# A gate stage with ScalarE seeding the hidden layer's row product and another order of work around the residual, the counts and the logits

**Profile.** The page is one execution under the profiler, slowest core; times in us unless marked ns, Lnnn a source line. Parts: engine busy times, 40 slices in busy tenths (PEclk is TensorE's granted clock), DMA queues, the critical chain, the costliest instruction groups (busy, mean ns, idle before and its releaser), DMA issues. The chain is left out here.

```text
span 1150.5 us, 34218 instructions
## 1 busy us (share of the span) xinstructions
PE 939.3 (82%) x12773; PEld 661.5 (57%) x12774; DVE 746.7 (65%) x2246; ACT 555.7 (48%) x1120; POOL 450.3 (39%) x579
## 2 busy tenths in 40 slices
PE   8899898898885399999498897938898887527995
PEld 4466566566563388888344445737555553216884
DVE  3568776676744455555468886963587778754664
ACT  1466563564442154444267774243464444315663
POOL 1001314314426344444347761002035544564776
PEclk6799997998897699999789998966999998758998
DMA  2011102116201221111233424022211116011110
GB/s 88 20 39 47 48 29 57 48 30 195 73 16 42 78 82 55 57 52 58 66 91 84 93 38 159 5 90 92 62 52 58 57 58 194 10 47 45 51 55 21
DMA packets 122117, 73.15 MB, mean 64 GB/s; under 512 B 63363, under 2 KB 108521, under 8 KB 121600
## 3 DMA queue, kind: packets, MB, share of 16 engines
q1 hardware_dynamic: 113648, 57.80, 18.4%
q0 software_dynamic: 6656, 12.70, 3.2%
q10 hardware_dynamic: 1680, 0.80, 0.2%
HBM read 42.69 MB, written 27.51 MB: 61 GB/s over the span
## 5 line engine op out<-in xcount | busy, mean ns | idle before, releaser
L593 POOL DMA_INDIRECT regions_b<-a_xo,a_seat x64 | 65.7, 1026 | 173.5 <-DVE a_seat L891 156.4
L1154 ACT ACTIVATE bx_h<-bx_up,bx_cur 128x128 f32<-128x128 f32 x288 | 82.1, 369 | 104.3 <-PE bx_up L1125 98.1
L701 ACT ACTIVATE a_at<-a_scores 128x1024 f32<-128x1024 f32 x64 | 65.7, 1026 | 108.9 <-PE a_scores L463 104.7
L1083 POOL DMA_INDIRECT chosen_b<-bx_ys,bx_to x72 | 74.2, 1030 | 97.8 <-DVE bx_ys L1197 69.0
L1125 PE MATMUL bx_up<-bx_xT,bx_cur 128*128 128x128 f32 x576 | 82.3, 287 | 5.9 <-DVE bx_cur L1170 4.2
L1107 PE MATMUL bx_down<-bk_w,bx_h 128*128 x576 | 82.0, 285 | 1.0 <-ACT bx_h L1154 1.0
L1125 PEld LDWEIGHTS bx_up<-bx_xT,bx_cur 128*128 128x128 f32 x576 | 71.2, 194 | 15.7 <-DVE bx_cur L1170 10.2
L458 PE MATMUL a_scores<-a_rk,a_kx 32*128 32x128 f32 (+3 forms) x1024 | 67.1, 306 | 11.3 <-issue 6.2
L458 PEld LDWEIGHTS a_scores<-a_rk,a_kx 32*128 32x128 f32 x1024 | 50.6, 200 | 44.0 <-issue 34.7
L1107 PEld LDWEIGHTS bx_down<-bk_w,bx_h 128*128 128x128 f32 x576 | 69.8, 191 | 4.9 <-issue 1.8
L463 PE MATMUL a_scores<-a_rk,a_kx 32*128 32x32 f32 (+3 forms) x1024 | 63.4, 286 | 11.0 <-issue 10.6
(11 more groups left out here) (443 smaller groups left out, 2463.2 us busy)
## 6 DMA issues: line engine op xcount, KB each, us to landing
bx_xs<-regions_b SPq DMA_DIRECT2D x72, 65.0 KB, 1.8
bk_w<-in_b_w SPq DMA_DIRECT2D x16, 256.0 KB
space<-in_d_w SPq DMA_DIRECT2D x16, 256.0 KB, 5.1
c_part<-chosen_b SPq DMA_DIRECT2D x15, 256.0 KB
dx_xs<-regions_d SPq DMA_DIRECT2D x40, 65.0 KB, 1.7
a_xp<-in_a_xT SPq DMA_DIRECT2D x8, 256.0 KB
a_xr<-in_x SPq DMA_DIRECT2D x8, 256.0 KB
lion_values<-a_vt SPq DMA_DIRECT2D x8, 256.0 KB, 3.1
```

The source lines that it names most:

```text
L593: nc.gpsimd.indirect_dma_start(route["regions"], bass.IndirectOffsetOnAxis(ap=seat[b][:, k, t:t + 1], axis=0), xo[b][k][:, t, :], None).th ...
L701: op(at[m % 2][:], S4[:, :, 0:320].rearrange("p g (q k) -> p g q k", q=2)[:, :, :, 0:P], ACT.Copy).then_inc(s_ata, 1)
L1083: nc.gpsimd.indirect_dma_start(dest, bass.IndirectOffsetOnAxis(ap=to[u][:, 0:1], axis=0), ys[u][:], None, bounds_check=dest.shape[0] - 1, ...
L1154: i = op(h[u % 2][:, f, :], BU[u % 2][:, f * P:(f + 1) * P], act_fn, bias=cur[u % 2][:, FC * P + f:FC * P + f + 1])
```

**Timings so far.**

| what | value |
|---|---|
| median of the 3 timed runs | 1151.31 us (1150.7 to 1154.88) |
| the profiled execution's own time | 1152.44 us |
| its span | 1150.5 us |
| first `g_so` product shown to last scatter of the gate stage | about 780 to 1034 us of the span |
| VectorE adds the mix to the identity branch (line 2553), 8 times | from 829.9 to 1007.1 us |
| the whole program: TensorE / VectorE / ScalarE / GpSimd busy | 82% / 65% / 48% / 39% |

**Computes.**

```python
stats = jnp.concatenate([_stats(t) for t in (local_short, local_long, delta_out, v_direct)], -1)
hs_exp = jnp.broadcast_to(hs[:, :, None, :], (b, l, NH, hs.shape[-1]))
gin = jnp.concatenate([hs_exp, stats], -1)
logits = jax.nn.gelu(gin @ gW1 + gb1, approximate=False) @ gW2 + gb2
logits = logits / jnp.exp(log_temp)[None, None]
probs = jax.nn.softmax(logits, -1)
...
o = probs[..., 0:1] * local_short + probs[..., 1:2] * local_long + probs[..., 2:3] * delta_out + probs[..., 3:4] * v_direct
...
o = o * jax.lax.rsqrt(jnp.mean(o * o, -1, keepdims=True) + 1e-05) * o_norm_w
return o.reshape(b, l, NH * DV) @ Wo
...
x = _layernorm(x + _L1_attn_ref(x, ...), axis=-1)
x = _layernorm(x + _L1_ffn_ref(x, ...), axis=-1)
```

**Modification.**

- TensorE multiplies the rows by `g1` once per group, into `H[0]`, instead of once per head. ScalarE copies that product to SBUF (`expand`, into `xc`) and writes it, spread over the four heads of each token block, into the bank of each head (`seed`); TensorE then adds the statistics' product on top.
- `residual` of tiles 0 to 2 moves from the end of a turn to the next turn; `residual` of tile 3 and `project_out` of tile 3 come later in that turn, with `count` between them. The counts use the bank `Z` instead of `S` except in the last group, so the transposed statistics no longer wait for them.
- `identity` moves behind the first hidden statistics; the four `logits` come together, after `transition`.
- ScalarE: `norm` goes to the end of the turn, `square` of group n+2 before the square of the mix.
- VectorE: `dispatch` and `top_sums` go behind `sum_stats`, `best` behind the mean square.
- GpSimd: `pick_sums` goes ahead of `repeat`.

```diff
-        zcnt = S[:, TH * NA:TH * NA + NE * (GT + 1)]
+        hx = xc[:, 0].rearrange("p j c -> p (j c)")
+        zcnt = lambda n: (Z if n < NG - 1 else S)[:, 3 * ZC:3 * ZC + NE * (GT + 1)]
...
-            def hidden_state(m, j):
-                if j == 0:
-                    pe.wait_ge(s_xT[m % 3], 16 * (m // 3) + 16)
-                if m or j > 1:
-                    pe.wait_ge(s_hid, 4 * m + j - 1)
-                x = xT[m % 3][:].rearrange("p (k s c) -> p k s c", s=4, c=32)[:, :, j, :]
-                mm(H[j % 2].rearrange("p (k h c) -> p k h c", h=4, c=32), g1[:], x.unsqueeze(2).broadcast_to([P, 4, 4, 32]),
-                   start=True, stop=False)
+            def hidden_state(m):
+                pe.wait_ge(s_xT[m % 3], 16 * (m // 3) + 16)
+                if m:
+                    pe.wait_ge(s_hid, 4 * m - 1)
+                else:
+                    mm(H[1], g1[:], xT[0][:], start=True, stop=True)
+                mm(H[0], g1[:], xT[m % 3][:], start=True, stop=True).then_inc(s_hx, 1)
...
-                if m > 2:
-                    pe.wait_ge(s_got, m - 2)
...
             for n in range(NG):
                 rest, prepare, ahead = n + 2 < NG, n + 3 < NG, n + 1 < NG
-                if ahead:
-                    hidden_state(n + 1, 0)
                 if rest:
                     additions(n + 2, 0, 8)
                 if n:
-                    residual(n - 1, 3)
+                    for t in range(3):
+                        residual(n - 1, t)
                     project_out(n - 1, 0)
...
+                    carried(n + 2, 0, 8)
+                if n:
+                    residual(n - 1, 3)
                 if n > 1:
                     count(n - 2)
+                if n:
+                    project_out(n - 1, 3)
+                if rest:
+                    carried(n + 2, 8, 16)
...
+                identity(n)
                 if prepare:
                     w_and_u(n + 3, 1)
-                if ahead:
-                    hidden_state(n + 1, 2)
-                if prepare:
-                    transition(n + 3, 0, 0, 4)
-                if ahead:
-                    hidden_state(n + 1, 3)
-                if prepare:
-                    transition(n + 3, 0, 4, 8)
+                    transition(n + 3, 0)
...
                 if prepare:
-                    transition(n + 3, 1, 4, 8)
-                for t in range(3):
-                    residual(n, t)
+                    transition(n + 3, 1)
                 if ahead:
+                    for j in range(4):
+                        logits(n + 1, j)
+                if rest:
+                    hidden_state(n + 2)
+                if ahead:
                     logit_rows(n + 1)
...
GpSimd
                 if n >= 2:
                     scatter(n - 2)
+                if n:
+                    pick_sums(n - 1)
                 if n + 3 < NG:
                     repeat(n + 3, 0)
-                if n:
-                    pick_sums(n - 1)
...
ScalarE
                     op(hid[:, j, :], H[j % 2], ACT.Gelu, bias=gb1[:, 0:1]).then_inc(s_hid, 1)
+                    if j < 2:
+                        act.wait_ge(s_hid, 4 * m + j + 1)
+                        seed(m, j + 2)
+
+            def seed(m, j):
+
+                x = hx.rearrange("p (k s c) -> p k s c", s=4, c=32)[:, :, j, :]
+                op(H[j % 2].rearrange("p (k h c) -> p k h c", h=4, c=32), x.unsqueeze(2).broadcast_to([P, 4, 4, 32]),
+                   ACT.Copy).then_inc(s_seed, 1)
+
+            def expand(m):
+                act.wait_ge(s_hx, m + 1)
+                op(hx, H[0], ACT.Copy).then_inc(s_hxc, 1)
+                act.wait_ge(s_hxc, m + 1)
+                seed(m, 0)
+                seed(m, 1)
...
                 if n + 1 < NG:
                     norms(n + 1)
+                    expand(n + 1)
...
                     copy_wu(n + 3, 1)
-                if n:
-                    norm(n - 1)
+                if n + 2 < NG:
+                    square(n + 2)
                 act.wait_ge(s_o, n + 1)
                 op(o2[:], o[:], ACT.Square).then_inc(s_o2, 1)
...
                     logits(n + 1)
-                if n + 2 < NG:
-                    square(n + 2)
+                if n:
+                    norm(n - 1)
...
VectorE
-                if n >= 2:
-                    dispatch(n - 2)
-                    top_sums(n - 2)
-
                 dve.wait_ge(s_ex, n + 1)
...
                 if n:
                     sum_stats(n - 1)
+                if n >= 2:
+                    dispatch(n - 2)
+                    top_sums(n - 2)
...
-                if n:
-                    best(n - 1)
                 dve.wait_ge(s_o2, n + 1)
                 v.tensor_reduce(ms[:], o2[:], AX_X, ALU.add).then_inc(s_ms, 1)
                 if n:
+                    best(n - 1)
                     choose(n - 1)
```

More of the change, by code:

```diff
@@ L1885, in gate_stage @@
         s_tail = s("last_row_tails")
+        s_hx, s_hxc, s_seed = s("hidden_of_rows"), s("hidden_of_rows_copied"), s("hidden_seeds")
         s_pr, s_scat = s("row_tails"), [s("rows_scattered_0"), s("rows_scattered_1")]
@@ L2027, in hidden_statistics @@
                 pe.wait_ge(s_sT, m + 1)
-                mm(H[j % 2], g1s[quad[j], :], sT[quad[j], :], start=False, stop=True).then_inc(s_h, 1)
+                pe.wait_ge(s_seed, 4 * m + j + 1)
+                mm(H[j % 2], g1s[quad[j], :], sT[quad[j], :], start=False, stop=True, skip_group_check=True).then_inc(s_h, 1)
             def logits(m, j):
@@ L2047, in count @@
                 pe.wait_ge(s_pk, n + 1)
-                pe.wait_ge(s_raw, min(n + 3, NG))
                 if n == NG - 1:
+                    pe.wait_ge(s_raw, NG)
+                elif n:
                     pe.wait_ge(s_got, n)
-                mm(zcnt[:, 0:GT * NE], C["before"], c0[:, 2:].rearrange("p t e -> p (t e)"),
+                mm(zcnt(n)[:, 0:GT * NE], C["before"], c0[:, 2:].rearrange("p t e -> p (t e)"),
                    start=True, stop=False, skip_group_check=True)
-                mm(zcnt, C["ones"], c2[:].rearrange("p t e -> p (t e)"), start=False, stop=True,
+                mm(zcnt(n), C["ones"], c2[:].rearrange("p t e -> p (t e)"), start=False, stop=True,
                    skip_group_check=True).then_inc(s_cnt, 1)
@@ L2059, in residual @@
                     pe.wait_ge(s_xo, n)
+                    if n > 1:
+                        pe.wait_ge(s_got, n - 1)
                 elif t == 3:
@@ L2077, in _ @@
             w_and_u(1, 1)
-            hidden_state(0, 0)
+            hidden_state(0)
             transition(1, 0)
             transition(1, 1)
-            hidden_state(0, 1)
             additions(1)
@@ L2092, in _ @@
             w_and_u(2, 1)
-            hidden_state(0, 2)
             transition(2, 0)
-            hidden_state(0, 3)
             hidden_statistics(0, 2)
@@ L2102, in _ @@
             pe.wait_ge(s_xyc[1], 2)
+            hidden_state(1)
             for n in range(NG):
                 rest, prepare, ahead = n + 2 < NG, n + 3 < NG, n + 1 < NG
-                if ahead:
-                    hidden_state(n + 1, 0)
                 if rest:
@@ L2114, in _ @@
                 if n:
-                    for t in range(1, GT):
-                        project_out(n - 1, t)
+                    project_out(n - 1, 1)
+                    project_out(n - 1, 2)
                 if rest:
                     additions(n + 2, 12, 16)
[L2119 to L2122, removed]
-                if ahead:
-                    hidden_state(n + 1, 1)
-                if rest:
-                    carried(n + 2, 10, 16)
+                    carried(n + 2, 0, 8)
+                if n:
+                    residual(n - 1, 3)
                 if n > 1:
                     count(n - 2)
+                if n:
+                    project_out(n - 1, 3)
+                if rest:
+                    carried(n + 2, 8, 16)
                 if ahead:
@@ L2148, in _ @@
                     hidden_statistics(n + 1, 3)
-                    logits(n + 1, 0)
-                    logits(n + 1, 1)
                 if prepare:
-                    transition(n + 3, 1, 0, 4)
+                    transition(n + 3, 1)
                 if ahead:
-                    logits(n + 1, 2)
-                    logits(n + 1, 3)
-                if prepare:
-                    transition(n + 3, 1, 4, 8)
-                for t in range(3):
-                    residual(n, t)
+                    for j in range(4):
+                        logits(n + 1, j)
+                if rest:
+                    hidden_state(n + 2)
                 if ahead:
                     logit_rows(n + 1)
-            residual(NG - 1, 3)
             for t in range(GT):
+                residual(NG - 1, t)
+            for t in range(3):
                 project_out(NG - 1, t)
             count(NG - 2)
+            project_out(NG - 1, 3)
             count(NG - 1)
@@ L2285, in square @@
```

(6 more changed lines are left out.)

**Forecast.** It took TensorE to bound the early gate-stage groups and a ring through TensorE and VectorE the middle ones. Gains of 4, 6.6 and 4 us sum to 14.6 us off 1151.3, about 1137 us, range 1126 to 1149 us.

**Outcome.** Slower: a run takes 1.5% more time than it did.

The changed kernel took 1170.11 us (median of 10 runs, 1162.9 to 1180.58) against 1152.5 us of the kernel before (10 runs, 1148.01 to 1168.06). The ratio is 1.0151 with a 95% interval of 1.0125 to 1.0178, some 17 us. The profiled execution has a span of 1165.4 us against 1150.5 us.

What follows compares the result with a forecast made beforehand.

Steps and rivals of the forecast that it cites:

- TensorE sets the early groups, and they get 4 us shorter: Early gate-stage groups: TensorE holds them; 2 us of VectorE's wait comes back in each of two groups, 4 us.
- VectorE is nearly always busy in the middle: Middle of the gate stage: VectorE works 19.11 of 25 us, with TensorE close behind at 21.64 us.
- Three of four row products go, ScalarE gets 3 us in exchange: Per gate-stage group: TensorE loses three row products, 3.4 us; ScalarE gains a copy and four spreads, 3 us.
- The wait of 4.49 us is bound to the scatter, and shrinks as the scatter comes earlier, 6.6 us less in three turns: Middle gate-stage groups: VectorE's 4.49 us wait shrinks as GpSimd's scatter starts 1.5 us earlier, 2.2 us per group, 6.6 us.
- The last groups and the end, 4 us less: Last three gate-stage groups and the end: 1 us less each, 4 us in all.
- The strongest way to end slower was ScalarE's longer list, 1158 us: Gate stage rival: five added ScalarE operations delay VectorE 1.5 us in seven groups, about 1158 us; slower over 0.5%: chance 0.07.

**Why the prediction was wrong.**

A turn here is one group's pass through the gate stage, from one mix on VectorE to the next; there are seven, counted from 0. The main cause of the slowdown is a collision of the new order with GpSimd's scatter (four indirect transfers, about 5 us in each of turns 2 to 4). The change put the 64 products of the second transition back to back beside it, ahead of all four logits. There they came in bits and took 6.2 us in turn 2, instead of 1.93 us as in turns 0 and 1 or with the scatter moved. With ScalarE's square of the last group put back behind the logits in both, moving these scatters to turns 5 to 7 alone took the kernel from 1166.83 to 1143.78 us (from 1.3% over the kernel before to 0.8% under it) and turns 2 to 4 from 90.7 to 71.9 us. In the kernel before, the same move was worth 5.3 us in turns 2 to 4 and nothing in the time. The difference, 18.8 less 5.3, is 13.5 us that the new order pays more for the scatter. The second cause is a wait in turn 5: 7.6 us in the traces, and 3.3 us by the medians of the timed runs, whose intervals overlap, when the last group's square alone was put back.

Point by point, the prediction of 1137 us (14.6 us less) against 1170.11 us:

- **TensorE sets the early groups, and they get 4 us shorter.** Turns 0 and 1 got 0.4 us shorter (50.5 to 50.1 us), less than the 1.1 us by which two executions of the same work differ there. The wait of 2.83 us in turn 0 did fall to 1.34 us, but TensorE then idled 1.91 us in turn 0 and 1.84 us in turn 1 for ScalarE's copy of w and u.
- **VectorE is nearly always busy in the middle.** The row behind this had VectorE busy for 19.11 of 25 us and TensorE for 21.64, so it named the wrong engine as the fuller one.
- **Three of four row products go, ScalarE gets 3 us in exchange.** The sizes were right: a spread took 0.60 us and the copy 0.58 us. What I left out is where they stand. The two spreads between the gelus delay ScalarE's next copy, which TensorE needs. With the spreads alone in the old order the kernel took 1175.98 us, 1.5% over the one before, and TensorE waited 3.11 us in each of turns 2 to 4 for that copy.
- **The wait of 4.49 us is bound to the scatter, and shrinks as the scatter comes earlier, 6.6 us less in three turns.** This is the step that failed. The first half was right: with the scatter moved out of the old order the wait was 1.71 us. The scatter also came 1.5 us earlier against the turn's mix, as said: in turn 3, 2.3 us instead of 3.8 us behind its start. And the wait itself shrank, though by 2.8 us in three turns and not by 6.6: it was 4.45, 4.46 and 4.49 us before and 3.49, 3.51 and 3.58 us after. What failed is the conclusion that the turns shrink with it. I took the scatter's place as the only thing that changes, but the logits now stood behind the broken-up products, and VectorE waited for their rows another 8.2 us over the three turns. VectorE's work stayed the same, 65.1 and 65.2 us, and the three turns got 6.8 us longer. With the scatters out of these turns in both kernels, they were 5.9 us shorter in the new order (77.8 to 71.9 us), so the gain of the order is real and the collision takes it and more. The two kernels without scatters there, timed together, took 1156.58 and 1143.78 us.
- **The last groups and the end, 4 us less.** Turns 5 and 6 got 9.9 us longer. The prediction gave no mechanism for this term, and the square's new place is not in it. In turn 5 the square waits for the last group's delta rows, which SyncE issues behind 18 transfers of expert weights, and ScalarE waited 11.14 us. SyncE began these transfers 13 us later than before, since it waits for a projection of turn 4 on TensorE, so part of this wait comes from the long turn 4.
- **The strongest way to end slower was ScalarE's longer list, 1158 us.** That was the wrong rival in kind: in no trace did ScalarE's total work set a turn. Its order did, once through the copy of w and u and once through the square.

The clock fell too: 1.00 from 830 to 938 us before, 0.80 to 0.90 now, and 0.50 from 938 to 966 us. It fell behind idle time of TensorE (in turn 3, idle 2.06 us for the copy at 907.8 us, then 0.68 for 908 to 912 us and 0.50 for 912 to 916 us), and what ran at 1.2 GHz took nearly twice as long, as a row product of turn 4 with 2.08 us against 1.12 us. By the Trainium skill's page "TensorE: Matmul & The Clock Gate", Part 1, the gate follows how busy the engine has been; the rows agree in direction. How much of the loss is the clock is not separated. A moderate fall did no harm: with the scatters moved it was 0.86 over turns 0 to 4, and the seven turns together were the shortest of all (168.8 us). But 4.9 of the 6.8 us that turns 2 to 4 got longer lie in turn 4, where the clock was 0.50 and TensorE busy for 29.3 of 32.7 us. Products of constants in the idle time raised the clock only from 0.78 to 0.83, and to 0.60 in turn 4, and turns 2 to 4 stayed at 90.1 us. So the clock is part of how the collision costs time, and with the scatter gone from these turns the cost was gone too.

What stays open is how GpSimd's scatter slows TensorE. The profile puts the 0.4 us gaps down to issue, not to a semaphore or to another engine. Pieces of 32 products ran through beside the scatter in the kernel before, in 0.65 us, and the pieces of 64 broke up only after 38 to 52 products. Once, with the new order and the row product per head on TensorE, 64 such products ran beside the scatter of turn 4 in 1.87 us, unbroken. The Trainium skill's page "SBUF — State Buffer", section "Who interferes with whom", says that TensorE and ScalarE never wait on anyone at the memory's ports. That may hold for the ports, but TensorE does wait beside the scatter here: one to five products per 0.75 us. The same section says that a VectorE operation with at most one SBUF input, outside its two-port modes, does not contend with GpSimd. The operation that waited 4.49 us beside the scatter and 1.71 us without it reads one operand from SBUF and one from PSUM, so either this rule doesn't explain the wait or what it waited for was not a port. A slowed supply of instructions would fit both, but nothing here shows it.

**What to carry to other kernels.**

When an order of work is changed, look at each moved operation's own waits, not only at its length: an operation of 1.9 us carried a wait of 11 us with it, ahead of something that VectorE needed. Long runs of very small products beside GpSimd's indirect transfers are worth a look in the trace: here 64 in one piece broke up where 32 did not, and moving the transfers to stretches without small products gave 23 us, though those stretches and the end grew by 7.6 us in the traces. A wait that nothing in the program explains is the first thing to isolate before an order is built around it: here the wait itself shrank, and what caused it cost more in the new order, 6.3 us a turn instead of 1.8.

**What the runs showed of the hardware that was not expected.**

- A piece of 64 products of 32x32 with 64 columns took 1.10 to 1.93 us, and beside four indirect transfers of GpSimd, after 38 to 52 products, the rest came at one to five per 0.75 us. This was so in turns 2 to 4 of the changed kernel and, in two or all of these turns, of every other kernel in the new order with the scatter there. It was so in none of turns 0 and 1, which have no scatter, and nowhere with the scatter moved to turns without small products. In the changed kernel the products began to break up 0.9 to 1.7 us behind the start of the first indirect transfer. In the old order pieces of 32 took 0.65 us beside the transfers as without them; with the spreads added to that order, the last 8 to 17 of a piece of 32 came in bits as well.
- GpSimd's addition of a constant to 4 elements per partition took 2.17 us when it began just behind VectorE's multiplication of 128x2048 elements (2.26 us), and 0.23 us when it began ahead of it, in the changed kernel. The section of the Trainium skill's SBUF page named above gives such a block between GpSimd and a VectorE operation with two SBUF inputs; the traces agree.
